# Graph network with softmax and two convolutions: the third one-hot of the counting stage made on ScalarE

## The chip, the cores and the metric

The kernel runs on one core of a Trainium2 chip. The core has a matrix engine (TensorE, PE in the profile, with its weight loads as PEld), VectorE (DVE), ScalarE (ACT), GpSimd (POOL) and SyncE (SP, which here only issues transfers). Each engine works through its own list of instructions, and the engines wait for each other by semaphores. The metric is the device time of one execution in microseconds (us); lower is better.

## What is computed

The input is a graph with 3125 nodes and 100000 edges (src, dst), sorted by dst. A first layer gives each edge a message from its 16 features, weighs the messages with a softmax over the edges that share a destination, and sums them per node. After a layer norm come two graph convolutions with a log-softmax behind them, and a second layer norm. The convolutions are what this change touches. Cut to that:

```python
agg = jax.ops.segment_sum(x[src], dst, num_segments=n_nodes)
h = (1.0 + eps) * x + agg
h = jax.nn.relu(h @ wa + ba) @ wb + bb
```

The neighbour sum is done twice, over the same edges.

## The kernel before

The kernel turns the neighbour sum into a matrix product. It first counts, for each pair of nodes, how many edges go from one to the other. That count matrix `cnt` is then used by both convolutions as a plain matmul operand. Making `cnt` is the **counting stage**, and it is the only stage that the change edits.

The destinations are cut into `NW` = 160 windows of `WIN` = 20 nodes. A window's counts are one PSUM bank of 128 x 500 numbers: the partition is the source's low 7 bits, the column ("key") is the destination within the window and the high bits of the source (20 x 25 = 500). Edges come in units of 128 edges, three units (`EU` = 3) to a step. There are `RT` = 420 steps, so 1260 units. How many steps a window has depends on the data: the table `win_iter` holds the bounds, and every window has at least one. The destinations are skewed, so the first windows have many steps and most of the later ones two.

For a unit, VectorE makes two one-hot matrices from one number per edge: `hot_lo` (128 x 128, a one where the column number equals the edge's low source bits, L1335) and `hot_key` (128 x 500, the same for the key, L1336). PE multiplies them (L725), which adds 128 edges to the window's counts. A window begins and ends with a matmul by zeros (L721, L726) that opens and closes the accumulation. ScalarE then copies the bank into `cnt` (L940, the eviction), and PE may use that bank again four windows later. Window 0 is also copied as numbers of full precision (L945), since its counts may be too large for the narrow type.

Each of the three units has one buffer of its own, `hot_lo[:, q]` and `hot_key[:, q]`. So VectorE may make unit q of a step only when PE has multiplied unit q of the step before. PE tells it with `hot_used`, one count per matmul, and VectorE tells PE with `hot_ready`, one count per `hot_key`.

Of the order: VectorE's 420 steps are written out one after the other in Python (`for r in range(RT)`), with no loop on the engine. PE and ScalarE run a loop of ten rounds of 16 windows. At the start of each round PE loads 17 window bounds from memory (`window_iters`, L310), and inside a window it loops over the window's steps. ScalarE before needs no bounds, since it acts once per window.

Of the kernel before, what the change touches and what calls it, by code (L numbers as in the profile page):

```python
# [15 lines left out]
F32 = mybir.dt.float32  # L16
BF16 = mybir.dt.bfloat16
FP16 = mybir.dt.float16
I32 = mybir.dt.int32
ALU = mybir.AluOpType  # L20
ACT = mybir.ActivationFunctionType
AX = mybir.AxisListType

P = 128
# [4 lines left out]
NT = -(-N // P)  # L29
# [11 lines left out]
WIN = 20  # L41
NW = NP // WIN
WG = 16
CW = WIN * NT
EU = 3
UNITS = -(-E // (EU * P))
RT = E // (EU * P) + NW
# [17 lines left out]
def ge(eng, sema, value):  # L65

    if not isinstance(value, int) or value > 0:
        eng.wait_ge(sema, value)


def program(nc, x, src, dst, ef, w_msg, b_msg, w_att, b_att, gin, out):
    with ExitStack() as ctx:
# [3 lines left out]
        def sb(name, shape, dt, at=ctx):  # L76
            return at.enter_context(nc.sbuf_tensor(name, shape, dt))

        def dram(name, shape, dt):
# [18 lines left out]
        bank = [quad[:, i, :] for i in range(4)] + [ctx.enter_context(nc.psum_tensor(f"bank{i}", [P, 512], F32)) for i in range(4, 8)]  # L98
# [7 lines left out]
        iota_lo = sb("iota_lo", [P, P], FP16)  # L106
# [9 lines left out]
        lo_r = sb("lo_r", [P, EU, RT], BF16)  # L116
# [104 lines left out]
        cnt = sb("cnt", [P, NT, NP], BF16, ginx)  # L221
# [7 lines left out]
        full = sb("full", [P, CW], F32, ginx)  # L229
# [4 lines left out]
        wins = ExitStack()  # L234
        hot_lo = sb("hot_lo", [P, EU, P], BF16, wins)
        hot_key = sb("hot_key", [P, EU, CW], BF16, wins)
        key_s = sb("key_s", [P, EU, RT], F32, wins)
        lo_s = sb("lo_s", [P, EU, RT], F32, wins)
        wins.close()
        convs = ExitStack()  # L240
        xs = sb("xs", [P, NT, 3, F], BF16, convs)
# [20 lines left out]
            max_kept, sums_kept, fence_in, scan_done, back_done, scans_ready, mc_done, node_max_turned,  # L262
            sub_done, wexp_done, wmul_done, own_done, node_ps, node_add, ln_var, ln_sd, x1_ready, hot_ready,
            hot_used, win_ps, win_ev, gin_in, xs_ready, conv_ps, conv_ev, xt_ps, xt_ev, hid_ps, hid_ev, map2,
            lsm_e, lsm_s, lsm_l, y_ready, out_done, zero_ready, x_zero, iters_bcast, units_ready, src_out, left_made, acc_zero,
            tile_hot_ready, step_owners, left_ready, left_or, left_out, left_past, any_ready, any_turned,
            flag_ready, zeros_out, left_in, left_ps, left_kept, sums_out, extra_in, agg_ready
        ) = [sem(n) for n in (
# [6 lines left out]
            "max_turned max_kept sums_kept fence_in scan_done back_done scans_ready mc_done node_max_turned "  # L275
            "sub_done wexp_done wmul_done own_done node_ps node_add ln_var ln_sd x1_ready hot_ready hot_used "
            "win_ps win_ev gin_in xs_ready conv_ps conv_ev xt_ps xt_ev hid_ps hid_ev map2 lsm_e lsm_s lsm_l "
            "y_ready out_done zero_ready x_zero iters_bcast units_ready src_out left_made acc_zero tile_hot_ready step_owners left_ready "
            "left_or left_out left_past any_ready any_turned flag_ready zeros_out left_in left_ps left_kept "
            "sums_out extra_in agg_ready").split()]  # L280
        ef_ld = [sem(f"ef_ld{i}") for i in range(2)]
# [22 lines left out]
        def dense_windows(eng):  # L304

            return eng.value_load(counts[0:1, 2:3], min_val=0, max_val=NW - 1) + 1

        def window_iters(engine, v):

            return nc.values_load_multi_w_load_instructions(win_iter[0:1, bass.ds(WG * v, WG + 1)], [engine], min_val=0,  # L310
                                                            max_val=RT)[1]
# [248 lines left out]
        def _(pe):  # L560
# [31 lines left out]
            for k in range(2):  # L592
                for q in range(EU):
                    for c in range(RC):
                        n = min(P, RT - c * P)
# [117 lines left out]
            def windows(v):  # L713

                iters = window_iters(mybir.EngineType.PE, v)
                for b in range(WG):
                    w = WG * v + b
                    ge(pe, win_ev, w - 3)
                    ge(pe, left_past, w - 3)
                    pe.nop(nofuse=True)  # L720
                    pe.matmul(bank[b % 4][:, 0:CW], zero_b[:, 0:P], zero_b[:, :], start=True, stop=False)  # L721
                    with pe.Fori(iters[b], iters[b + 1]) as r:
                        for q in range(EU):
                            pe.wait_ge(hot_ready, EU * r + q + 1)
                            pe.matmul(bank[b % 4][:, 0:CW], hot_lo[:, q, :], hot_key[:, q, :], start=False, stop=False).then_inc(hot_used, 1)  # L725
                    pe.matmul(bank[b % 4][:, 0:CW], zero_b[:, 0:P], zero_b[:, :], start=False, stop=True).then_inc(win_ps, 1)  # L726

            windows(0)
            with pe.Fori(1, NW // WG) as v:
                windows(v)  # L730
# [67 lines left out]
        def _(act):  # L798
# [132 lines left out]
            act.wait_ge(zero_ready, 1)  # L931
            hw = dense_windows(act)

            def windows(v):

                for b in range(WG):
                    w = WG * v + b
                    act.wait_ge(win_ps, w + 1)
                    act.nop(nofuse=True)
                    act.activation(cnt[:, :, bass.ds(w * WIN, WIN)],  # L940
                                   bank[b % 4][:, 0:CW].rearrange("p (n h) -> p h n", h=NT), ACT.Copy).then_inc(win_ev, 1)
                    with act.If(w < hw):
                        act.wait_ge(left_out, w * 16 + 16)
                        act.nop(nofuse=True)
                        act.activation(full[:, :], bank[b % 4][:, 0:CW], ACT.Copy).then_inc(left_ready, 1)  # L945
                        act.wait_ge(left_ready, w + 1)
                        act.nop(nofuse=True)
                    act.sem_inc(left_past, 1)

            windows(0)  # L950
            with act.Fori(1, NW // WG) as v:
                windows(v)

            for c in range(2):
                for q in range(NB + 1):
                    if q < NB:
                        k, n = c * NB + q, BLOCKS[q][1]
# [5 lines left out]
                    if q >= 1:  # L963
                        k, n = c * NB + q - 1, BLOCKS[q - 1][1]
# [11 lines left out]
        def _(dve):  # L976
            done = [0]

            def link(ins):
                done[0] += 1  # L980
                ins.then_inc(dve_step, 1)
                dve.wait_ge(dve_step, done[0])
# [340 lines left out]

            link(dve.tensor_copy(key_s[:, :, :], key_r[:, :, :]))
            link(dve.tensor_copy(lo_s[:, :, :], lo_r[:, :, :]))
            link(dve.memset(left_any[:, :], 0.0))
            dve.memset(zero_b[:, :], 0.0).then_inc(zero_ready, 1)
            dve.sem_inc(left_out, 16)
            dve.sem_inc(left_or, 1)
            hw = dense_windows(dve)  # L1330

            for r in range(RT):
                for q in range(EU):
                    ge(dve, hot_used, EU * (r - 1) + q + 1)
                    dve.tensor_scalar(hot_lo[:, q, :], iota_lo[:, :], lo_s[:, q, r:r + 1], None, ALU.is_equal)  # L1335
                    dve.tensor_scalar(hot_key[:, q, :], iota_key[:, :], key_s[:, q, r:r + 1], None,  # L1336
                                      ALU.is_equal).then_inc(hot_ready, 1)

# [83 lines left out]
```

## Time and profile before

| what | before |
|---|---|
| median of three runs | 3122.85 us (3116.11 to 3124.9) |
| the profiled execution, its own time | 3118.32 us |
| span of that execution (first to last instruction) | 3116.5 us |
| VectorE busy, share of the span | 77% |
| TensorE busy | 65% |
| ScalarE busy | 25% |
| GpSimd busy | 40%, all of it ahead of the counting stage |

The counting stage lies between 2346 and 2960 us of the span. Behind it are the two convolutions, to the end. In the rows below a time is in us from the start of the span unless it says ns, and a line like L725 is a line of the code printed above. In a row of a group of instructions, what stands behind the first bar is the busy time and the mean ns of one, and behind the second the idle time of the engine just before them with what ended it. Two instructions of one engine may overlap: a row gives each one's own duration, and the distance between two starts says how fast the engine takes them.

### The profile page before, as it was taken

The page shows a single profiled execution, that of the slowest core. Times are in us where ns is not written, and L with a number is a line of the kernel's source. Part 1 is how long each engine was busy: PE and PEld are TensorE (multiplying, and loading weights), DVE is VectorE, ACT ScalarE, POOL GpSimd, SP SyncE. Part 2 cuts the span into 40 slices and gives each one's busy share as a digit, 9 for nine tenths or more (in the row PEclk, how much of TensorE's full clock was granted, in tenths as well). Part 3 has the DMA queues.
Part 4 walks back from the last instruction along what each step waited for, and adds up shares of the span by engine and source line. Part 5 has one row for each costly group of instructions (what it writes and reads, how often), then busy time and mean ns, then how long its engine had stood idle before and what let it go on. Part 6 is the DMA issues. An engine that isn't in the chain of part 4 may idle for free.

```text
span 3116.5 us, 33890 instructions
## 1 busy us (share of the span) xinstructions
PE 2036.7 (65%) x6500; PEld 813.3 (26%) x6501; DVE 2393.3 (77%) x4667; ACT 766.5 (25%) x1167; POOL 1240.8 (40%) x1330
## 2 busy tenths in 40 slices
PE   0002777777777777777777760166637888787888
PEld 0001333333333333333333320022211222222233
DVE  3644878888888888888888859998899999888800
ACT  2130323232332323233233310133310011111212
POOL 4063777777777777777777730000000000000000
PEclk9999999999999999999999985599978999899987
DMA  3332111111111111111111120166620000000000
GB/s 132 128 125 67 44 46 49 46 51 43 51 48 46 49 46 51 45 50 48 46 51 49 46 89 0 51 187 182 184 86 4 1 1 0 0 0 0 0 1 3
DMA packets 85670, 167.14 MB, mean 54 GB/s; under 512 B 29980, under 2 KB 44905, under 8 KB 84446
## 3 DMA queue, kind: packets, MB, share of 16 engines
q1 hardware_dynamic: 44136, 103.71, 10.0%
q0 software_dynamic: 38352, 35.64, 6.0%
q10 hardware_dynamic: 3138, 27.34, 2.1%
q14 instruction: 33, 0.27, 0.0%
q8 instruction: 11, 0.18, 0.0%
HBM read 101.36 MB, written 66.13 MB: 54 GB/s over the span
## 4 chain that ended last, share of the span: by engine, by line
POOL 34%; issue 24%; PE 22%; DVE 11%; DMA 6%; DVEq 1%; POOLq 1%; SPq 1%; ACT 0%; ACTq 0%
POOL hb L534 29%; PE quad L725 12%; DMA md<-group_sums 4%; PE quad L763 3%; DVE mt L1239 2%; PE bank L693 2%; DVE hot_key L1336 1%; PE quad L721 1%; PE quad L726 1%; POOL srow L480 1%; POOL estc L516 1%; DVE md L1258 1%; DVE hot_lo L1335 1%; POOL er L505 1%; POOL idxi L530 1%
## 5 line engine op out<-in xcount | busy, mean ns | idle before, releaser
L534 POOL DMA_INDIRECT hb<-x_table,idxi x888 | 980.0, 1104 | 320.1 <-issue 236.8
L626 PE MATMUL bank<-em,identf 128*128 128x512 f32 x1776 | 948.0, 638 | 89.7 <-ACT spb L868 82.3
L1176 DVE TENSOR_TENSOR em<-quad,hb 128x1024 f32<-128x1024 f32 x444 | 524.8, 1219 | 287.9 <-DMA hb<-x_table,idxi 267.4
L725 PE MATMUL quad<-hot_key,hot_lo 128*128 128x500 bf16 x1260 | 459.8, 399 | 31.6 <-DVE hot_key L1336 1.2
L616 PE MATMUL quad<-wst,eft 100*128 100x512 bf16 x888 | 283.6, 424 | 293.7 <-DVE em L1176 293.5
L1336 DVE TENSOR_SCALAR hot_key<-iota_key,key_s 128x500 bf16<-128x500 f16 x1260 | 437.3, 347 | 0.0
L626 PEld LDWEIGHTS bank<-em,identf 128*128 128x128 f32 x1776 | 334.8, 203 | 357.3 <-issue 216.2
L1335 DVE TENSOR_SCALAR hot_lo<-iota_lo,lo_s 128x128 bf16<-128x128 f16 x1260 | 316.0, 251 | 75.1 <-PE quad L725 74.5
L857 ACT ACTIVATE em<-em 128x1024 f32<-128x1024 f32 x222 | 234.6, 1057 | 227.0 <-DVE em L1213 218.3
L1184 DVE TENSOR_TENSOR em<-em 128x1024 f32<-128x1024 f32 x222 | 270.4, 1218 | 0.0
L1213 DVE TENSOR_TENSOR em<-em,spb 128x1024 f32<-128x1024 f32 x222 | 262.1, 1222 | 3.8
L693 PE MATMUL bank<-md,own_hot 128*128 128x512 f32 x272 | 163.5, 685 | 100.0 <-DVE md L1258 99.9
L616 PEld LDWEIGHTS quad<-wst,eft 100*128 100x128 bf16 x888 | 81.7, 103 | 563.3 <-DVE em L1176 431.5
L940 ACT ACTIVATE cnt<-quad 128x500 f32 (+1 forms) x160 | 93.9, 587 | 519.7 <-PE quad L726 519.7
L725 PEld LDWEIGHTS quad<-hot_key,hot_lo 128*128 128x128 bf16 x1260 | 123.0, 98 | 350.5 <-DVE hot_key L1336 315.6
L852 ACT ACTIVATE eft<-bank 100x1024 bf16<-100x1024 bf16 x111 | 113.6, 1023 | 266.1 <-PE bank L607 260.4
L1202 DVE TENSOR_TENSOR mx<-mx,em 128x512 f32<-128x512 f32 x222 | 151.8, 684 | 0.1
L687 PE MATMUL quad<-identf,mc 128*128 128x128 f32 x272 | 54.8, 285 | 147.5 <-ACT mc L908 147.5
L847 ACT ACTIVATE blk<-empty 128x8 bf16 (+1 forms) x111 | 26.5, 238 | 490.9 <-DMA blk<-edge_rows,estc 490.9
L519 POOL DMA_INDIRECT blk<-edge_rows,estc x112 | 109.4, 977 | 86.7 <-POOL estc L516 85.3
L721 PE MATMUL quad<-zero_b 128*128 128x500 bf16 x160 | 63.3, 396 | 114.6 <-issue 114.6
L557 POOL MEMSET x_sb<- 128x400 f32 x1 | 0.4, 431 | 279.6 <-ACT mc L908 279.6
(264 smaller groups left out, 1819.0 us busy)
## 6 DMA issues: line engine op xcount, KB each, us to landing
md<-group_sums SPq DMA_DIRECT2D x136, 384.0 KB, 3.0
group_sums<-spb SPq DMA_DIRECT2D x111, 384.0 KB, 2.5
edge_rows<-rows ACTq DMA_DIRECT2D x8, 2490.2 KB
hb<-x_table,idxi POOLq DMA_INDIRECT x888, 2.4
ef_in<-in_edge_attr ACTq DMA_DIRECT2D x8, 781.2 KB
fence<-fence_d SPq DMA_DIRECT2D x1, 3840.2 KB, 11.4
blk<-edge_rows,estc POOLq DMA_INDIRECT x112, 3.1
srow<-dst_rows,found_i POOLq DMA_INDIRECT x25, 6.2
```

Of the source, the lines that this page charges most:

```text
L534: pool.indirect_dma_start(hb[:, b, j, :], None, x_table, bass.IndirectOffsetOnAxis(ap=idxi[:, b, j:j + 1], axis=0)).then_inc(h_in[b], 16)
L616: mm = pe.matmul(bank[j % 4][:, :], eft[:, b, j, :], wst[:, :], start=True, stop=True)
L626: mm = pe.matmul(bank[5][:, :], identf[:, :], em[:, b, j, :, :, :].rearrange("p i a o -> p (i a o)"), start=(j == 0), stop=(j == G - 1))
L693: pe.matmul(bank[4 + b][:, :], own_hot[:, b, :], md[:, b, C:3 * C], start=True, stop=True).then_inc(node_ps, 1)
L725: pe.matmul(bank[b % 4][:, 0:CW], hot_lo[:, q, :], hot_key[:, q, :], start=False, stop=False).then_inc(hot_used, 1)
L857: act.activation(scores(b, 4 * q, 4), scores(b, 4 * q, 4), ACT.Exp).then_inc(exp_done, 1)
L1176: dve.tensor_tensor(em[:, b, 2 * q:2 * q + 2, :, :, :].rearrange("p j i a o -> p (j i) (a o)"), quad[:, 2 * q % 4:2 * q % 4 + 2, :].rearra ...
L1184: dve.tensor_tensor(messages(b, 4 * q, 4), messages(b, 4 * q, 4), scores(b, 4 * q, 4), ALU.mult).then_inc(weighed, 1)
L1202: dve.tensor_tensor(halves, halves, scores(b, 4 + 2 * q, 2), ALU.max).then_inc(max_taken, 1)
L1213: dve.tensor_tensor(slots, slots, spb[:, b, 0:C].rearrange("p (i o) -> p i o", i=F).unsqueeze(1) .to_broadcast([P, 4, F, F]), ALU.subtract ...
L1335: dve.tensor_scalar(hot_lo[:, q, :], iota_lo[:, :], lo_s[:, q, r:r + 1], None, ALU.is_equal)
L1336: dve.tensor_scalar(hot_key[:, q, :], iota_key[:, :], key_s[:, q, r:r + 1], None, ALU.is_equal).then_inc(hot_ready, 1)
```

## The change

ScalarE gets a loop over each window's steps, of its own. In every step it makes the third unit's `hot_lo` with two activations: the square of (column number minus the edge's low bits) into a new tile `hot_sq`, and then Relu(1 - square), which is one where the two are equal and zero elsewhere. VectorE keeps `hot_lo` of the first two units and `hot_key` of all three. A new semaphore `lo_ready` counts ScalarE's steps: PE waits for it ahead of the third matmul of each step. The new semaphore `sq_done` holds the Relu back until the square is written. The Relu also waits until PE has multiplied all units of the step before. ScalarE now loads the 17 window bounds in each round too. Its eviction of a window comes one window later: behind the loop of the next window's steps. VectorE prepares two small tiles ahead of the stage (`minus_lo`, the negated low bits of the third unit, and `one_col`).

```diff
+                            if q == EU - 1:
+                                pe.wait_ge(lo_ready, r + 2)
                             pe.wait_ge(hot_ready, EU * r + q + 1)
                             pe.matmul(bank[b % 4][:, 0:CW], hot_lo[:, q, :], hot_key[:, q, :], start=False, stop=False).then_inc(hot_used, 1)
...
+            act.sem_inc(lo_ready, 1)
...
+            def windows(v, first=False):
+
+                iters = window_iters(mybir.EngineType.Activation, v)
                 for b in range(WG):
                     w = WG * v + b
...
+                    with act.Fori(iters[b], iters[b + 1]) as r:
+                        act.wait_ge(lo_ready, r + 1)
                         act.nop(nofuse=True)
...
+                        act.activation(hot_sq[:, :], iota_lo[:, :], ACT.Square, bias=minus_lo[:, bass.ds(r, 1)]).then_inc(sq_done, 1)
+                        act.wait_ge(sq_done, r + 1)
+                        act.wait_ge(hot_used, EU * r + EU)
+                        act.activation(hot_lo[:, EU - 1, :], hot_sq[:, :], ACT.Relu, bias=one_col[:, :], scale=-1.0).then_inc(lo_ready, 1)
+                    if b >= 1 or not first:
+                        keep_counts(w - 1, (b + 3) % 4)
...
+            keep_counts(NW - 1, 3)
...
+            link(dve.tensor_scalar(minus_lo[:, :], lo_r[:, EU - 1, :], -1.0, None, ALU.mult))
+            link(dve.memset(one_col[:, :], 1.0))
+            dve.sem_inc(hot_used, EU)
...
-                    ge(dve, hot_used, EU * (r - 1) + q + 1)
-                    dve.tensor_scalar(hot_lo[:, q, :], iota_lo[:, :], lo_s[:, q, r:r + 1], None, ALU.is_equal)
+                    dve.wait_ge(hot_used, EU * r + q + 1)
+                    if q < EU - 1:
+                        dve.tensor_scalar(hot_lo[:, q, :], iota_lo[:, :], lo_s[:, q, r:r + 1], None, ALU.is_equal)
```

`keep_counts(w, b)` holds the old body of ScalarE's window loop, unchanged: wait for the closed bank, copy it into `cnt`, and for the windows that need it copy it in full precision.

ScalarE's instructions for one window inside the loop of rounds, before. ISA is an instruction on registers, and the names in brackets are the semaphores that the row waits for:

```order
L940 ISA [waits win_ps]
L940 ACTIVATE cnt<-quad 128x25x20
L942 COMPARE_AND_BRANCH
L943 ISA
L945 ACTIVATE full<-quad 128x500 [waits left_out]
L942 UNCONDITIONAL_BRANCH [waits left_ready]
L938 REGISTER_ALU
```

The same place with the change, one window (lines here are of the changed code; L945 is now the eviction):

```order
L960 UNCONDITIONAL_BRANCH
L960 ISA
L963 ISA [waits lo_ready]
L963 ACTIVATE hot_sq<-iota_lo,minus_lo 128x128
L965 ISA [waits sq_done]
L966 ACTIVATE hot_lo<-hot_sq,one_col 128x128 [waits hot_used]
L960 REGISTER_ALU
L960 COMPARE_AND_BRANCH
L943 REGISTER_ALU
L945 ISA [waits win_ps]
L945 ACTIVATE cnt<-quad 128x25x20
L947 COMPARE_AND_BRANCH
```

The rows from L960 ISA to L960 COMPARE_AND_BRANCH repeat once for each step; the eviction has moved behind them.

PE's loop over a window's steps, before:

```order
L722 ISA
L725 MATMUL quad<-hot_key,hot_lo 128x500 [waits hot_ready]
L724 REGISTER_ALU
L725 MATMUL quad<-hot_key,hot_lo 128x500 [waits hot_ready]
L724 REGISTER_ALU
L725 MATMUL quad<-hot_key,hot_lo 128x500 [waits hot_ready]
L722 REGISTER_ALU
L722 COMPARE_AND_BRANCH
```

And with the change:

```order
L725 ISA
L730 MATMUL quad<-hot_key,hot_lo 128x500 [waits hot_ready]
L729 REGISTER_ALU
L730 MATMUL quad<-hot_key,hot_lo 128x500 [waits hot_ready]
L728 REGISTER_ALU
L729 REGISTER_ALU [waits lo_ready]
L730 MATMUL quad<-hot_key,hot_lo 128x500 [waits hot_ready]
```

One register instruction with a wait for ScalarE now stands ahead of the third matmul.

## Rows read from the trace of the kernel before

**Rows 1.** The page, busy time of each engine, share of the span, instructions:

```profile
PE 2036.7 (65%) x6500; PEld 813.3 (26%) x6501; DVE 2393.3 (77%) x4667; ACT 766.5 (25%) x1167; POOL 1240.8 (40%) x1330
```

**Rows 2.** Groups of instructions of the counting stage, 2346 to 2960 us:

```profile
L725 PE MATMUL quad<-hot_key,hot_lo 128*128 128x500 bf16 x1260 | 459.8, 399 | 31.6 <-DVE hot_key L1336 1.2
L1336 DVE TENSOR_SCALAR hot_key<-iota_key,key_s 128x500 bf16<-128x500 f16 x1260 | 437.3, 347 | 0.0
L1335 DVE TENSOR_SCALAR hot_lo<-iota_lo,lo_s 128x128 bf16<-128x128 f16 x1260 | 316.0, 251 | 75.1 <-PE quad L725 74.5 <-issue 0.5
...
L940 ACT ACTIVATE cnt<-quad 128x500 f32 (+1 forms) x160 | 93.9, 587 | 519.7 <-PE quad L726 519.7
L721 PE MATMUL quad<-zero_b 128*128 128x500 bf16 x160 | 63.3, 396 | 114.6 <-issue 114.6
```

**Rows 3.** Waits, same stretch: who waited for whom, total us, times, longest us:

```profile
ACT cnt L940 <- PE quad L726: 519.7, 160, 38.4
PEld quad L725 <- DVE hot_key L1336: 315.6, 961, 0.7
...
DVE hot_lo L1335 <- PE quad L725: 74.5, 18, 7.2
```

**Rows 4.** Timeline around the end of a window: start us, duration us, engine:

```profile
2502.35 0.24 DVE L1335 TENSOR_SCALAR hot_lo<-iota_lo,lo_s 128x128 bf16<-128x128 f16 x1
...
2502.52 0.34 DVE L1336 TENSOR_SCALAR hot_key<-iota_key,key_s 128x500 bf16<-128x500 f16 x1
...
2502.72 0.38 PE L726 MATMUL quad<-zero_b 128*128 128x500 bf16 x1
2502.78 0.24 DVE L1335 TENSOR_SCALAR hot_lo<-iota_lo,lo_s 128x128 bf16<-128x128 f16 x1
...
2502.95 0.37 PE L721 MATMUL quad<-zero_b 128*128 128x500 bf16 x1
...
2503.27 0.59 ACT L940 ACTIVATE cnt<-quad 128x500 f32 x1 [3.17 <-PE quad L726]
...
2503.62 0.25 DVE L1335 TENSOR_SCALAR hot_lo<-iota_lo,lo_s 128x128 bf16<-128x128 f16 x1
```

**Rows 5.** Timeline across a new round of 16 windows:

```profile
2667.57 0.38 PE L726 MATMUL quad<-zero_b 128*128 128x500 bf16 x1
...
2674.99 2.71 PE L725 MATMUL quad<-hot_key,hot_lo 128*128 128x500 bf16 x6
...
2675.66 0.25 DVE L1335 TENSOR_SCALAR hot_lo<-iota_lo,lo_s 128x128 bf16<-128x128 f16 x1 [7.10 <-PE quad L725]
```

**Rows 6.** PE's L725 by rounds of 16 windows: stretch, length, busy (count), granted clock:

```profile
2346.00:2484.00 138.00, 110.75 (x297) 28.52 (x297) 0.96 0.01 3
...
2617.00:2675.00 58.00, 42.45 (x118) 11.55 (x119) 0.91 0.00 0
```

**Rows 7.** ScalarE's activations in the whole span, by line and shape:

```profile
L857 ACT ACTIVATE em<-em 128x1024 f32<-128x1024 f32 x222 | 234.6, 1057 | 227.0 <-DVE em L1213 218.3
...
L912 ACT ACTIVATE md<-md 128x256 f32<-128x256 f32 x136 | 56.7, 417 | 124.2 <-DVE md L1252 124.2
...
L967 ACT ACTIVATE ut<-bank,gba 16x512 f32<-16x512 f32 x12 | 8.1, 678 | 29.4 <-PE bank L775 29.4
...
L960 ACT ACTIVATE xt<-quad 16x512 f32<-16x512 f32 x12 | 7.0, 581 | 15.4 <-PE quad L758 15.2
...
L967 ACT ACTIVATE ut<-bank,gba 16x128 f32<-16x128 f32 x2 | 0.7, 357 | 5.3 <-PE bank L775 5.3
...
L960 ACT ACTIVATE xt<-quad 16x128 f32<-16x128 f32 x2 | 0.5, 249 | 0.0
```

**Rows 8.** Timeline, two activations of ScalarE back to back, behind window 0:

```profile
2380.87 0.59 ACT L940 ACTIVATE cnt<-quad 128x500 bf16<-128x500 f32 x1 [38.36 <-PE quad L726]
...
2381.36 0.58 ACT L945 ACTIVATE full<-quad 128x500 f32<-128x500 f32 x1
```

**Rows 9.** Timeline near the end, one hand-over from ScalarE to VectorE:

```profile
3106.20 0.23 ACT L971 ACTIVATE st<-st 128x25 f32<-128x25 f32 x1
...
3106.46 0.57 DVE L1398 TENSOR_TENSOR hn<-hn,st 128x400 f32<-128x400 f32 x1 [0.97 <-ACT st L971]
```

**Rows 10.** Timeline, one of VectorE's conversions ahead of the stage:

```profile
2344.46 0.82 DVE L1325 CAST lo_s<-lo_r 128x1260 f32<-128x1260 bf16 x1
```

More of the change, by code:

```diff
@@ L238, in program @@
         lo_s = sb("lo_s", [P, EU, RT], F32, wins)
+        minus_lo = sb("minus_lo", [P, RT], F32, wins)
+        hot_sq = sb("hot_sq", [P, P], BF16, wins)
+        one_col = sb("one_col", [P, 1], F32, wins)
         wins.close()
@@ L264, in program @@
             hot_used, win_ps, win_ev, gin_in, xs_ready, conv_ps, conv_ev, xt_ps, xt_ev, hid_ps, hid_ev, map2,
-            lsm_e, lsm_s, lsm_l, y_ready, out_done, zero_ready, x_zero, iters_bcast, units_ready, src_out, left_made, acc_zero,
+            lsm_e, lsm_s, lsm_l, y_ready, out_done, zero_ready, x_zero, iters_bcast, units_ready, src_out, lo_ready, sq_done, left_made, acc_zero,
             tile_hot_ready, step_owners, left_ready, left_or, left_out, left_past, any_ready, any_turned,
@@ L277, in program @@
             "win_ps win_ev gin_in xs_ready conv_ps conv_ev xt_ps xt_ev hid_ps hid_ev map2 lsm_e lsm_s lsm_l "
-            "y_ready out_done zero_ready x_zero iters_bcast units_ready src_out left_made acc_zero tile_hot_ready step_owners left_ready "
+            "y_ready out_done zero_ready x_zero iters_bcast units_ready src_out lo_ready sq_done left_made acc_zero tile_hot_ready step_owners left_ready "
             "left_or left_out left_past any_ready any_turned flag_ready zeros_out left_in left_ps left_kept "
@@ L932, in _, with keep_counts @@
             hw = dense_windows(act)
-            def windows(v):
+            act.sem_inc(lo_ready, 1)
+            def keep_counts(w, b):
+                act.wait_ge(win_ps, w + 1)
+                act.nop(nofuse=True)
+                act.activation(cnt[:, :, bass.ds(w * WIN, WIN)],
+                                   bank[b % 4][:, 0:CW].rearrange("p (n h) -> p h n", h=NT), ACT.Copy).then_inc(win_ev, 1)
+                with act.If(w < hw):
+                    act.wait_ge(left_out, w * 16 + 16)
+                    act.nop(nofuse=True)
+                    act.activation(full[:, :], bank[b % 4][:, 0:CW], ACT.Copy).then_inc(left_ready, 1)
+                    act.wait_ge(left_ready, w + 1)
+                    act.nop(nofuse=True)
+                act.sem_inc(left_past, 1)
@@ L936, in windows @@
+            def windows(v, first=False):
+                iters = window_iters(mybir.EngineType.Activation, v)
                 for b in range(WG):
                     w = WG * v + b
[L938 to L943, printed above, removed]
-                        act.nop(nofuse=True)
-                        act.activation(full[:, :], bank[b % 4][:, 0:CW], ACT.Copy).then_inc(left_ready, 1)
-                        act.wait_ge(left_ready, w + 1)
-                        act.nop(nofuse=True)
@@ L948, in windows @@
-                    act.sem_inc(left_past, 1)
-            windows(0)
+                    with act.Fori(iters[b], iters[b + 1]) as r:
+                        act.wait_ge(lo_ready, r + 1)
+                        act.nop(nofuse=True)
+                        act.activation(hot_sq[:, :], iota_lo[:, :], ACT.Square, bias=minus_lo[:, bass.ds(r, 1)]).then_inc(sq_done, 1)
+                        act.wait_ge(sq_done, r + 1)
+                        act.wait_ge(hot_used, EU * r + EU)
+                        act.activation(hot_lo[:, EU - 1, :], hot_sq[:, :], ACT.Relu, bias=one_col[:, :], scale=-1.0).then_inc(lo_ready, 1)
@@ L951, in _ @@
+                    if b >= 1 or not first:
+                        keep_counts(w - 1, (b + 3) % 4)
+            windows(0, True)
             with act.Fori(1, NW // WG) as v:
                 windows(v)
+            keep_counts(NW - 1, 3)
             for c in range(2):
```

## The prediction, made before the change was run

> **What bounds the kernel now.** I read the page's first part, then the groups of the counting stage, then its waits, then the timeline of single steps. VectorE is busy 77% of the span [rows 1], but only the 614 us of the counting stage matter here. There VectorE has 1260 pairs of one-hots to make [rows 2], and its only idle time is 75.1 us in front of `hot_lo`, nearly all of it waiting for PE. PE in turn waits 961 times for `hot_key` [rows 3], and ScalarE is busy 94 us and idles the rest. So VectorE sets the pace, except at a few places where PE does.
>
> The pace is a distance between starts, since VectorE's instructions overlap. In [rows 4] a `hot_lo` starts at 2502.35, its `hot_key` at 2502.52 and the next `hot_lo` at 2502.78; three units later one starts at 2503.62. So a `hot_lo` takes 0.165 us of the engine, a `hot_key` 0.26, and a step of three units (2503.62 - 2502.35) 1.27 us. 420 steps make 533 us. With the 75 us of waiting that is 608, and the stage is explained.
>
> The 75 us are the rounds. Each of the ten rounds of 16 windows begins with PE loading its bounds: PE's last matmul of a round starts at 2667.57, the first multiplying one of the next at 2674.99, and VectorE stands still for 7.10 us [rows 5]. The change leaves that as it is.
>
> **What it removes.** One `hot_lo` of each step: 420 x 0.165 = 69 us of VectorE's time. A step then costs VectorE 1.27 - 0.165 = 1.105 us. PE could follow: two of its matmuls start 0.23 us apart when nothing holds them (2502.72 and 2502.95 in [rows 4]), which is 0.7 us for a step. If nothing else were late, the stage would lose all 69 us.
>
> **What it adds on ScalarE in each step.** A ring: Square, a semaphore, Relu, a semaphore, the next Square. Nothing in it overlaps, because the Relu waits for the Square's write and the next Square for the Relu.
>
> - The two activations. No row has one of 128 columns from SBUF with a bias per partition. Without such a bias, 1024 columns take 1057 ns and 256 take 417 [rows 7], so 0.833 ns a column, and 128 would take 310. What the bias adds is read where Relu with a bias (L967) stands beside a copy without one (L960), both from PSUM: 357 - 249 = 108 ns at 128 columns, 678 - 581 = 97 at 512 [rows 7]. I take 310 + 97 = 407 ns for each. The ends are 357, the measured Relu of that width, and 418.
> - The way from the Relu's end to the next Square: a wait, a register instruction for the bias's address, the activation. The eviction before has the same three rows, and it starts 0.17 us after the closing matmul's end (2502.72 + 0.38 = 3.10, then 2503.27) [rows 4]. I take 0.17. The loop's own branch runs while the 0.4 us of the Relu are under way.
> - The way from the Square to the Relu has one register instruction and no separate wait. It lies between the 0.03 us of a bare hand-over (3106.20 + 0.23, then 3106.46) [rows 9] and 0.17. I take 0.12, nearer to the second.
>
> The ring is 2 x 0.407 + 0.17 + 0.12 = 1.104 us a step. That is VectorE's new 1.105: **the two are level**, and ScalarE has no slack within a step. The ends are 2 x 0.357 + 0.17 + 0.03 = 0.91 and 2 x 0.418 + 0.17 + 0.17 = 1.18. The other ring, from Relu to PE's third matmul and back to the next Relu, is 0.41 + about 0.1 + 0.38 + 0.03 = 0.92 us [rows 4, 9], so PE's new wait is not the longest way as long as the clock is high.
>
> **What it adds at each window's end.** The eviction (587 ns, [rows 2]) used to lie beside VectorE's work. Now it stands in ScalarE's queue between the last Relu of one window and the first Square of the next, and VectorE is only one step ahead, so it soon stops too. Its register instructions run under the Relu. Two activations in a row start 0.49 us apart (2380.87 and 2381.36) [rows 8], though the first one lasts 0.59. So the next Square comes about 0.5 us after the Relu instead of 0.17. With a little for the next loop's entry I take 0.35 us a window. The ends are 0.31 and the whole 0.59. Of 160 windows, nine begin a round behind PE's load and one begins the stage; there ScalarE loads its own 17 bounds while PE loads the same, and I take that as hidden. If it were not, the Square and the Relu would come late nine times, some 9 us. The rest is 150 x 0.35 = 52.5 us, and with the ring level with VectorE nothing makes it good.
>
> **The rest.** `minus_lo` and `one_col` stand ahead of the stage on VectorE's own path: a third of the 0.82 us conversion [rows 10] and a short write with their hand-overs, 0.6 us. The last eviction is where it was. VectorE's new wait ahead of `hot_key` replaces the one ahead of `hot_lo`, with the next step's one-hots queued behind it and PE waiting for these.
>
> **The sum.** 420 x 1.105 + 52.5 = 517 against 533, so 16.4 us less, and 0.6 back: 15.8. The profiled execution of 3118.3 would take 3102.5; on the median of 3122.85, 4.5 us above it, that is **3107 us**. The gain comes from the windows with many steps. The first 16 windows have 297 / 3 = 99 steps, about six each, against 118 / 3 / 16, about 2.5, in the fourth round [rows 6]: a window of two steps saves 0.33 and pays 0.35.
>
> **A rule that speaks on this.** By [rows 7] and the sum above I price one activation at 407 ns. The Trainium skill, page "ScalarE: Activation LUTs", section "What ACT_TABLE_LOAD costs", gives 280 ns + 0.833 ns a column for an activation with a bias pointer, which is 387 ns here; no row shows that shape. By it the ring would be 1.064 and the time about 3088. The same page's "Rules for kernel authors" tells to use VectorE and not ScalarE for plain arithmetic such as Relu. By the rows that holds for the work itself, two activations of 0.407 for one `hot_lo` of 0.165, and what the change counts on is only that ScalarE is idle.
>
> **Rivals.**
>
> - *Shorter ring.* If the activations take 357 ns as the Relu row does, the ring is 1.004. The first 99 steps then go at VectorE's 1.105 and take 109 us. The other 321 steps in 144 windows, 135 of them paying, take 321 x 1.004 + 135 x 0.35 = 370. Together 479, 54 less than 533, so 3069; with activations of 0.38 us, about 3084. For it: the one row of a Relu of that width. Against: it reads PSUM, and a copy of that width from PSUM is 60 ns below the 310 of SBUF [rows 7].
> - *Longer ring, slower.* Above 1.105 each 0.01 us of the ring costs 4.2 us, so the change turns to a loss from 1.143 us a step, 0.04 above my sum. At 1.20, within 0.02 of the upper end, it is 40 us more than forecast: 3147. The place is ScalarE between `lo_ready` and the Relu; VectorE then waits for PE in every step, and PE for ScalarE. For it: five terms, each of which could only be read from another place, and no row with two dependent activations. Against: each term is at or near the upper of its two ends.
> - *No change.* With a window's end at 0.45 instead of 0.35, the eviction half overlapped, 15 us go and the time is 3122. It is then as if nothing were done: VectorE's share falls, and its wait rises by as much.
> - *PE at its low clock.* Behind each round's pause the granted clock halves, which the mean of 0.91 shows [rows 6], and six matmuls take 2.71 us [rows 5], 0.42 from start to start. If ScalarE's stops kept PE there all the time, a step would take 1.25 and a window's two zero matmuls 0.83: 420 x 1.25 + 160 x 0.83 = 658, so about 3245. Against: before, PE was busy half of the time with pauses in every unit and the clock came back each time.
>
> **How the numbers follow.** What a measurement of this kernel can tell from no change is about 0.3%, 9.4 us. The forecast (a gain of 9.4 to 30 us, 3093 to 3113) gets 0.37, the shorter ring 0.20, no change 0.20, the longer ring 0.20, the low clock 0.03. So faster has 0.57, same 0.20, slower 0.23. Both ends of all unknowns at once (ring 0.91, or ring 1.18 with 0.59 a window) would give 3062 and 3172; that all lie at one end is unlikely. The range from 3075 to 3150 leaves out the far part of the shorter ring (0.08) and of the longer, with the low clock (0.10).
>
> **What the profile after would show.** Right: Square and Relu at about 0.41 us each, one Relu every 1.10 to 1.11 us inside the first windows, the first Square of a window 0.5 us behind the eviction's start, VectorE's wait for PE risen from 75 to about 125 us, and the stage 16 us shorter. Wrong: Relus closer than 1.05 or farther than 1.14 us apart; VectorE's wait unchanged (then ScalarE is not the bound); PE's mean clock below 0.85 in the stage; or ScalarE's load of the bounds ending behind PE's.

## The result and the profile after

The change makes the kernel faster. Its median is 3086.42 us (3079.96 to 3090.59, five runs) against 3121.57 us (3110.75 to 3124.9) for the kernel before in the same session: a ratio of **0.9904**, with a 95% interval from 0.9889 to 0.9919, some 30 us. The forecast was 3107. The sign and the range hold; the gain of 15.8 us was about half of what came. The two profiled executions took 3118.32 and 3088.45 us, so the traces can be compared directly: 29.9 us less.

Where the 29.9 us lie is read off the multiplying matmuls of the counting stage, from the start of the first to the start of the last:

| part of the span | before | after | difference |
|---|---|---|---|
| ahead of the first one | 2352.8 | 2352.3 | -0.5 |
| first round of 16 windows (99 steps) | 124.9 | 112.5 | -12.4 |
| the other nine rounds (321 steps) | 408.5 | 394.6 | -13.9 |
| the nine pauses between rounds | 68.9 | 68.6 | -0.3 |
| behind the last one (convolutions) | 161.4 | 158.6 | -2.8 |

The stage gave 26.6 us where the sum said 16.4. The first line of the page, and the groups of the stage after, in the same columns as [rows 1] and [rows 2] (line numbers are of the changed code):

```profile
PE 1990.7 (64%) x6500; PEld 812.1 (26%) x6501; DVE 2346.3 (76%) x4249; ACT 1086.0 (35%) x2007; POOL 1239.2 (40%) x1330
```

```profile
L730 PE MATMUL quad<-hot_key,hot_lo 128*128 128x500 bf16 x1260 | 419.7, 396 | 42.5 <-DVE hot_key L1361 4.8 <-ACT hot_lo L966 2.9
L1361 DVE TENSOR_SCALAR hot_key<-iota_key,key_s 128x500 bf16<-128x500 f16 x1260 | 399.1, 345 | 0.6 <-PE quad L730 0.6
L1360 DVE TENSOR_SCALAR hot_lo<-iota_lo,lo_s 128x128 bf16<-128x128 f16 x840 | 210.4, 250 | 92.7 <-PE quad L730 78.3 <-issue 0.5
L966 ACT ACTIVATE hot_lo<-hot_sq,one_col 128x128 bf16<-128x128 bf16 x420 | 168.6, 401 | 68.4 <-PE quad L730 23.4
L963 ACT ACTIVATE hot_sq<-iota_lo,minus_lo 128x128 bf16<-128x128 f16 x420 | 168.5, 401 | 104.6 <-issue 59.7 <-ACT hot_lo L966 44.3 <-ACT full L950 0.4
...
L945 ACT ACTIVATE cnt<-quad 128x500 f32 (+1 forms) x160 | 93.6, 585 | 0.9 <-PE quad L731 0.3 <-issue 0.2
```

The eviction used to wait 519.7 us [rows 2]; now it waits 0.9, so ScalarE always arrives late at it. Both new activations take 401 ns. The reader should notice what these rows do not show: no line says that VectorE waits for ScalarE, since PE stands between them, and PE's own wait for ScalarE is 2.9 us. The bound is seen only in distances between starts. ScalarE's timeline in a window of three steps of the second round (start, duration, and the idle time with its releaser):

```profile
2501.10 0.40 ACT L963 ACTIVATE hot_sq<-iota_lo,minus_lo 128x128 bf16<-128x128 f16 x1
2501.62 0.40 ACT L966 ACTIVATE hot_lo<-hot_sq,one_col 128x128 bf16<-128x128 bf16 x1
2502.19 0.40 ACT L963 ACTIVATE hot_sq<-iota_lo,minus_lo 128x128 bf16<-128x128 f16 x1 [0.17 <-ACT hot_lo L966]
2502.70 0.40 ACT L966 ACTIVATE hot_lo<-hot_sq,one_col 128x128 bf16<-128x128 bf16 x1
...
2503.79 0.40 ACT L966 ACTIVATE hot_lo<-hot_sq,one_col 128x128 bf16<-128x128 bf16 x1
2504.15 0.59 ACT L945 ACTIVATE cnt<-quad 128x500 f32 x1
2504.67 0.40 ACT L963 ACTIVATE hot_sq<-iota_lo,minus_lo 128x128 bf16<-128x128 f16 x1
```

From Square to Square is 1.086 us (2501.10 to 2502.19): 0.515 to the Relu and 0.571 back. At the window's end the next Square comes 0.88 us behind the Relu (2503.79 to 2504.67), which is 0.31 more than 0.571. And this is the end of a window in the first round:

```profile
2432.08 0.40 ACT L966 ACTIVATE hot_lo<-hot_sq,one_col 128x128 bf16<-128x128 bf16 x1
2432.39 0.57 ACT L945 ACTIVATE cnt<-quad 128x500 bf16<-128x500 f32 x1
2432.86 0.39 ACT L963 ACTIVATE hot_sq<-iota_lo,minus_lo 128x128 bf16<-128x128 f16 x1
```

There it is 0.78 us, 0.20 more than in a step. The first round is written outside the loop of rounds, its window numbers are constants, and the two register instructions that make the eviction's address are missing from ScalarE's list.

The pitch of a window (us between the opening zero matmuls of a window and the next; medians; the first two and the last window of each round left out) shows what bounds which window. The last column counts the windows.

| steps | before | forecast, 1.104 n + 0.35 | after | constant bias | no ScalarE | windows |
|---|---|---|---|---|---|---|
| 1 | 1.28 | 1.45 | 1.39 | 1.39 | 1.14 | 6 |
| 2 | 2.53 | 2.56 | 2.49 | 2.36 | 2.33 | 79 |
| 3 | 3.80 | 3.66 | 3.57 | 3.43 | 3.44 | 31 |
| 4 | 5.07 | 4.77 | 4.54 | 4.51 | 4.52 | 7 |
| 5 | 6.33 | 5.87 | 5.62 | 5.62 | 5.62 | 4 |

Up to three steps, after follows ScalarE: 1.086 n + 0.31 gives 1.40, 2.48 and 3.57. At four and five steps it stands within 0.02 of the column of a kernel without ScalarE's work (below), and so do the single windows of six and seven steps, so ScalarE costs next to nothing there. The one window of eight steps is an exception (9.82 against 8.95): ahead of its first Square stands the eviction of window 0 with its second copy, and that Square starts 1.77 us behind the last Relu instead of 0.78.

### The profile page after: what moved, and what is told of

It is laid out like the page before. It is cut to its first block, busy times and chain, and to the rows that moved or that the text cites. A ratio compares the mean times of both kernels' runs of the same rounds, so it can differ in the third digit from the quotient of the medians.

```text
span 3086.6 us, 37763 instructions
## 1 busy us (share of the span) xinstructions
PE 1990.7 (64%) x6500; PEld 812.1 (26%) x6501; DVE 2346.3 (76%) x4249; ACT 1086.0 (35%) x2007; POOL 1239.2 (40%) x1330
## 4 chain that ended last, share of the span: by engine, by line
POOL 34%; issue 26%; PE 12%; DVE 10%; DMA 7%; ACT 6%; ACTq 2%; DVEq 1%; POOLq 1%; SPq 1%
POOL hb L537 30%; PE quad L730 4%; DMA md<-group_sums 4%; ACT hot_sq L963 3%; PE quad L768 3%; ACT hot_lo L966 2%; DVE mt L1260 2%; PE bank L696 2%; POOL srow L483 1%; DVE hot_key L1361 1%; POOL estc L519 1%; DVE md L1279 1%; POOL er L508 1%; POOL idxi L533 1%; POOL group_table L500 1%
## 5 line engine op out<-in xcount | busy, mean ns | idle before, releaser
L730 PE MATMUL quad<-hot_key,hot_lo 128*128 128x500 bf16 x1260 | 419.7, 396 | 42.5 <-DVE hot_key L1361 4.8
L1361 DVE TENSOR_SCALAR hot_key<-iota_key,key_s 128x500 bf16<-128x500 f16 x1260 | 399.1, 345 | 0.6 <-PE quad L730 0.6
L1360 DVE TENSOR_SCALAR hot_lo<-iota_lo,lo_s 128x128 bf16<-128x128 f16 x840 | 210.4, 250 | 92.7 <-PE quad L730 78.3
L963 ACT ACTIVATE hot_sq<-iota_lo,minus_lo 128x128 bf16<-128x128 f16 x420 | 168.5, 401 | 104.6 <-issue 59.7
L966 ACT ACTIVATE hot_lo<-hot_sq,one_col 128x128 bf16<-128x128 bf16 x420 | 168.6, 401 | 68.4 <-PE quad L730 23.4
```

Of the source, the lines that this page charges most:

```text
L963: act.activation(hot_sq[:, :], iota_lo[:, :], ACT.Square, bias=minus_lo[:, bass.ds(r, 1)]).then_inc(sq_done, 1)
L966: act.activation(hot_lo[:, EU - 1, :], hot_sq[:, :], ACT.Relu, bias=one_col[:, :], scale=-1.0).then_inc(lo_ready, 1)
```

## The experiments

My theory, R: **ScalarE's ring and its window end** set the pace of the short windows. Against it stood the possibility that the removed `hot_lo` alone sets the time and ScalarE is hidden, and that something on PE or VectorE costs the rest.

**A constant as the Relu's bias.** It reads no bias column.

```diff
-act.activation(hot_lo[:, EU - 1, :], hot_sq[:, :], ACT.Relu, bias=one_col[:, :], scale=-1.0).then_inc(lo_ready, 1)
+act.activation(hot_lo[:, EU - 1, :], hot_sq[:, :], ACT.Relu, bias=1.0, scale=-1.0).then_inc(lo_ready, 1)
```

> The changed kernel with one edit: the Relu's bias is the constant 1.0 in the instruction and not a column of memory, so each Relu should take about 0.30 us and not 0.40. Theory R (ScalarE's ring of Square and Relu sets the pace of most windows): the ring falls from 1.086 to about 0.99 us a step, a two-step window from 2.49 to 2.29, a three-step one from 3.57 to VectorE's 3.32, and the whole by about 30 us, to 3057. Theory V (VectorE's 1.105 us a step sets the pace, and ScalarE's lateness is mostly hidden): less than 6 us, 3081 to 3087.

3083.68 us, ratio 0.9884 (0.9867 to 0.9901). The stage is 15.9 us shorter than after, half of R's figure. The whole time alone would not have told R from V: 3083.68 lies inside V's 3081 to 3087, since in this execution the part ahead of the stage was 5.7 us and the part behind it 4.9 us longer than in after. The stage, which alone has the edit, decides it. The Relu's group and ScalarE's timeline around the end of a window:

```profile
L966 ACT ACTIVATE hot_lo<-hot_sq 128x128 bf16<-128x128 bf16 x420 | 130.0, 309 | 76.8 <-PE quad L730 39.8
```

```profile
2717.21 0.31 ACT L966 ACTIVATE hot_lo<-hot_sq 128x128 bf16<-128x128 bf16 x1
2717.57 0.59 ACT L945 ACTIVATE cnt<-quad 128x500 f32 x1
2718.09 0.40 ACT L963 ACTIVATE hot_sq<-iota_lo,minus_lo 128x128 bf16<-128x128 f16 x1
```

The Relu fell from 401 to 309 ns, and the ring with it to 0.995. But from the Relu to the eviction it is still 0.36 us, and 0.52 from there to the Square: the window end did not shrink with the activation. The stretch is set by ScalarE's list of register, branch and wait instructions, not by the Relu's length, so it now costs 0.40 beside a ring of 0.995. The rest of R's figure was lost where ScalarE stopped being the bound: at three steps and more the pitches are those without ScalarE.

**A second copy ahead of each eviction.** It lengthens ScalarE's window end and nothing else.

```diff
...
+act.activation(again[:, :], bank[b % 4][:, 0:CW], ACT.Copy).then_inc(again_done, 1)
+act.wait_ge(again_done, w + 1)
+act.nop(nofuse=True)
```

> The changed kernel with a second copy of each window's bank (to a tile that nobody reads) on ScalarE ahead of the eviction, which waits for it: 0.58 + 0.17 us more in ScalarE's queue between one window's last Relu and the next one's first Square. Theory R (the eviction's place between two rings is on the path): 150 windows x 0.75 us = 112 us more, about 3198. Theory V: hidden beside VectorE's work of a window, less than 15 us, below 3102.

3213.12 us, ratio 1.0312 (1.0294 to 1.0329), the stage 116.7 us longer than after: R. The two copies with their wait:

```profile
2722.33 0.57 ACT L947 ACTIVATE again<-quad 128x500 bf16<-128x500 f32 x1
2723.07 0.59 ACT L950 ACTIVATE cnt<-quad 128x500 f32 x1 [0.17 <-ACT again L947]
```

The eviction moved back by 0.74 us (2722.33 to 2723.07). For 150 windows that makes 111 us, close to the 112 expected and the 116.7 measured.

**A longer Square.** It works on 256 columns instead of 128, and the Relu uses the first half.

```diff
-act.activation(hot_sq[:, :], iota_lo[:, :], ACT.Square, bias=minus_lo[:, bass.ds(r, 1)]).then_inc(sq_done, 1)
+act.activation(hot_sq[:, :], iota_key[:, 0:2 * P], ACT.Square, bias=minus_lo[:, bass.ds(r, 1)]).then_inc(sq_done, 1)
...
```

> The changed kernel with a Square of 256 columns (of which the Relu uses the first 128): 0.107 us more in ScalarE's ring, nothing else. Theory R: ring 1.19 us, two-step windows 2.70, three-step ones 3.89; 420 x 0.107 = 45 us more, a little less where VectorE was the later one before: 3126 to 3132. Theory V: below 10 us more.

3133.44 us, ratio 1.0050 (1.0034 to 1.0065), the stage 40.0 us longer than after, near R's 45 or a little less and far from V's 10; the whole time is 1.4 us above the interval that R gave. The Square took 507 ns instead of 401:

```profile
L963 ACT ACTIVATE hot_sq<-iota_key,minus_lo 128x256 bf16<-128x256 f16 x420 | 213.1, 507 | 104.6 <-issue 59.7 <-ACT hot_lo L966 44.3 <-ACT full L950 0.4
```

So 0.106 us a step turn this change into a loss.

**No one-hot on ScalarE.** Its loops and PE's new wait are gone.

```diff
-                            if q == EU - 1:
-                                pe.wait_ge(lo_ready, r + 2)
...
-                    with act.Fori(iters[b], iters[b + 1]) as r:
...
+            link(dve.memset(hot_lo[:, EU - 1, :], 0.0))
```

> The changed kernel without ScalarE's one-hots and loops (the third hot_lo is left at zero, so that third of the counts is left out) and without PE's wait for them; VectorE's work is as in the changed kernel. Both theories: VectorE's 1.105 us a step alone, two-step windows 2.21 us and three-step ones 3.32, the stage 69 us below the kernel before: about 3052. The distance from the changed kernel (3086) is then what ScalarE's lateness still costs: about 34 us by theory R; by theory V it is below 10, and this run lies at 3077 or above.

3072.92 us, ratio 0.9848 (0.9828 to 0.9868): **the 3052 of both theories was missed by 21 us**. The stage fell by 44.9 us against before, not by the 69 us that the forecast gave it if nothing else were late. Against after it is 18.3 us shorter: that is what ScalarE's lateness costs, about half of R's 34 and more than V's 10. Per step VectorE does what the forecast took (the median from one step's first `hot_lo` to the next one's is 1.104 us), but each window adds about 0.1, which before does not have (1.267 n fits it at every n).

**The whole thing again on another chip.**

> The kernel before once more, for its trace on the same chip as the three beside it. Between PE's first and last multiplying matmul of the counting stage 602 us as before (within 1); what lies ahead of it and behind it may differ by some us from execution to execution. If the part of the gain that lies outside the stage (some 3 to 8 us) were the change's, it would come again against the next run; if it is spread of single executions, it will not have the same size.

> The changed kernel once more, on the same chip: stage 576 us (within 1), so 26 to 27 us less than before; the whole 0.85 to 0.95% faster than the kernel before by theory R (the stage's 26.6 us alone), 1.1% if the rest belongs to the change too.

The kernel before measured 0.9995 of itself (0.9984 to 1.0006), the change 0.9921 (0.9908 to 0.9934), 24.6 us by the interval's middle. That is 0.79%, a little below the 0.85 to 0.95% expected. The stage of before came out at 600.7 us and not at 602 within 1, that of the change at 575.8 as expected, so it gave 24.9 us. The medians of the window pitches agree with the first pair's within 0.01. What lies outside the stage came again, 7.3 us here and 3.3 in the first pair: 2.8 us behind the stage both times, the rest ahead of it. About 25 to 30 us is what the change is worth, and a difference of 5 us in the total between sessions should not be explained.

**The eviction back in its own window**, where it stood before the change, behind the window's own steps.

```diff
-                    if b >= 1 or not first:
-                        keep_counts(w - 1, (b + 3) % 4)
+                    keep_counts(w, b)
```

> The changed kernel with ScalarE's eviction back at its old place, behind the window's own steps, so that ScalarE waits for PE's closing matmul ahead of the next window's first Square. From the last Relu: 0.1 to PE's third matmul, 0.27 to the closing one, 0.38 for it and 0.17 to the eviction, about 0.95 us later than in the changed kernel. Theory R: 150 x 0.95 = 142 us more, about 3225. Theory V: ScalarE catches up within the next window, less than 30 us more.

3246.33 us, ratio 1.0408 (1.0390 to 1.0427), the stage 152.7 us longer than after, where R gave 142 and V less than 30. ScalarE then stands still until the bank is closed:

```profile
2723.63 0.40 ACT L966 ACTIVATE hot_lo<-hot_sq,one_col 128x128 bf16<-128x128 bf16 x1 [0.77 <-PE quad L730]
2725.43 0.59 ACT L945 ACTIVATE cnt<-quad 128x500 f32 x1 [1.40 <-PE quad L731]
2725.96 0.40 ACT L963 ACTIVATE hot_sq<-iota_lo,minus_lo 128x128 bf16<-128x128 f16 x1
```

The line that delays each eviction by a window is what makes the change pay at all.

**A short closing matmul.** The question left was the 0.1 us a window without ScalarE. PE's closing zero matmul writes 25 columns instead of 500, here on top of the constant bias, and then in the kernel without ScalarE's one-hots.

```diff
-pe.matmul(bank[b % 4][:, 0:CW], zero_b[:, 0:P], zero_b[:, :], start=False, stop=True).then_inc(win_ps, 1)
+pe.matmul(bank[b % 4][:, 0:NT], zero_b[:, 0:P], zero_b[:, 0:NT], start=False, stop=True).then_inc(win_ps, 1)
```

> The run with the constant bias (a1), with the closing matmul by zeros cut from 500 to 25 columns. Theory P: in a1 the windows with two and three steps (2.36 and 3.43 us) are held by PE, which multiplies by zeros twice between two windows while VectorE has only one buffer a unit; about 0.16 us less of PE a window brings them to 2.30 and 3.32, and the stage from 560 to about 549. Theory Q: PE's zeros are not what holds them: no change beyond 2 us.

> The run without ScalarE's one-hots (a3; a third of the counts is left out) with the closing matmul by zeros cut from 500 to 25 columns. There is no ScalarE ring in it. Theory P (PE's two matmuls by zeros between windows hold VectorE, which has one buffer a unit): windows of two and three steps fall from 2.33 and 3.44 us towards VectorE's 2.21 and 3.32, to about 2.25 and 3.36, five-step ones from 5.62 to 5.54 as in b3, and the stage from 557 to about 546. Theory Q (the 0.1 us a window is not PE's zeros): two-step windows stay at 2.33, the stage within 2 us.

The whole kernel takes 3078.68 us, ratio 0.9863 (0.9847 to 0.9879), its stage 2.3 us less than with the constant bias alone. Without ScalarE it is 3071.19 us, ratio 0.9832 (0.9811 to 0.9853), the stage 7.1 less than with the long closing matmul. Both expectations of 11 us failed. In the first round the pitches fell by 0.05 to 0.09 us, at three steps as at six. In the rounds of the loop those of two and three steps stayed (2.37 and 3.44, and 2.33 and 3.43 without ScalarE). Of the 7.1 us, 4.6 lie in the first two windows behind the pauses, which begin at the low clock (granted 0.50), so this part is no price of an ordinary change of window. The kernel without ScalarE, at a change of window in the loop:

```profile
2725.83 0.65 PE L728 MATMUL quad<-hot_key,hot_lo 128*128 128x500 bf16 x2
...
2726.31 0.18 PE L729 MATMUL quad<-zero_b 128*128 128x25 bf16 x1
...
2726.53 0.37 PE L724 MATMUL quad<-zero_b 128*128 128x500 bf16 x1
2726.53 0.60 DVE L1352 TENSOR_SCALAR hot_key<-iota_key,key_s 128x500 bf16<-128x500 f16 x2
...
2726.75 0.83 PE L728 MATMUL quad<-hot_key,hot_lo 128*128 128x500 bf16 x3
2727.17 0.25 DVE L1351 TENSOR_SCALAR hot_lo<-iota_lo,lo_s 128x128 bf16<-128x128 f16 x1
```

PE's last multiplying matmul of the window starts at 2726.09 and the first of the next at 2726.75, 0.66 us later. VectorE's `hot_lo` for the window's second step needs that first matmul's end (2726.75 + 0.38 = 2727.13) and starts at 2727.17. By VectorE's own pace, 0.26 us behind the second of the two `hot_key` (it starts at 2726.53 + 0.60 - 0.34 = 2726.79), it would start at 2727.05: it is about 0.1 late. In the first round the same distance is 0.56 us, and 0.65 with the long closing matmul. In the loop it is 0.67 with the long one and 0.66 with the short one. So the wait for a free bank, with its register instruction, came under suspicion.

**One wait for two windows.** PE waits for free banks at every second window, for two at once.

```diff
-                    ge(pe, win_ev, w - 3)
-                    ge(pe, left_past, w - 3)
-                    pe.nop(nofuse=True)
+                    if b % 2 == 0:
+                        ge(pe, win_ev, w - 2)
+                        ge(pe, left_past, w - 2)
+                        pe.nop(nofuse=True)
```

> The kernel without ScalarE's one-hots and with the short closing matmul (a third of the counts is left out, as before), and in it PE waits for a free bank only at every second window, for two at once; the wait and its register instruction are gone from the other windows. Theory I: in the rounds that run as a loop, VectorE's 0.1 us a window is PE's change of window. Its last multiplying matmul of a window and the first of the next start 0.66 us apart there (2726.09 and 2726.75 in the kernel without the pairs) and 0.56 us in the first round, where the wait needs no register instruction; VectorE's hot_lo waits for the end of the first multiplying matmul (2726.75 + 0.38, and it starts at 2727.17). Then windows opened without the wait take 0.08 to 0.1 us less (2.23 to 2.26 for two steps), those opened with it stay at 2.33, and the stage falls from 550 to 541 to 545 us. Theory J: the 0.1 us has another source on VectorE's own side. Then the pitches of both kinds of window stay at 2.33 and 3.43, and the stage at 550 us within 2.

> The whole kernel with the constant bias and the short closing matmul, and the same pairs. By theory I two-step windows, where ScalarE's ring with its window end (2 x 0.995 + 0.40 = 2.39) is the bound, stay at 2.37; three-step windows (ring 3.39, now 3.43) gain up to 0.04 every second time: the stage falls from 557.5 by 0 to 2 us, the time from 3079 by as much. By theory J nothing moves.

Without ScalarE: 3060.43 us, ratio 0.9813 (0.9796 to 0.9829), and the stage is 544.1 us, 6.3 less, as theory I expected. Two changes of window, the first with the wait and the second without, in which the opening matmul starts 0.23 and 0.03 us behind the closing one:

```profile
2716.38 0.18 PE L730 MATMUL quad<-zero_b 128*128 128x25 bf16 x1
...
2716.61 0.37 PE L725 MATMUL quad<-zero_b 128*128 128x500 bf16 x1
...
2718.71 0.18 PE L730 MATMUL quad<-zero_b 128*128 128x25 bf16 x1
...
2718.74 0.37 PE L725 MATMUL quad<-zero_b 128*128 128x500 bf16 x1
```

From the last multiplying matmul of a window to the first of the next it is now 0.47 us where the wait is gone and 0.67 where it stays (medians). Two windows of two steps take 2.14 + 2.40 = 4.54 us instead of 2 x 2.33 = 4.66. My figure for the single window was wrong (the one with the wait rose to 2.40, the other fell by 0.19), the sum of both was right. So **PE's change of window** is behind the 0.1 us: taking the wait out of every second window gave back 0.06 us a window of the 0.12 above VectorE's own 2.21. What makes the other 0.06 no run shows; that it is the rest of the same change of window is likely. Before, with a step 0.16 us longer, VectorE does not feel it.

The whole kernel with pairs takes 3074.48 us, ratio 0.9857 (0.9841 to 0.9874), with a stage of 557.7 us against 557.5 without: no gain, which both theories allowed. ScalarE's ring with its window end (2 x 0.995 + 0.40 = 2.39) holds the two-step windows: in pairs they take (2.18 + 2.58) / 2 = 2.38. This kernel and the one with the short closing matmul are the fastest complete ones, 42 us below before. Their intervals don't tell them apart, nor clearly from the constant bias alone.

## Why the prediction was right in its sign and half in its size

- **VectorE's part held.** 1.105 us a step was forecast; the kernel without ScalarE's work shows 1.104.
- **The activations** were taken at 407 ns each and took 401. The wait from Relu to Square (0.17) was right, the way from Square to Relu was 0.115 instead of 0.12. The ring is 1.086, not 1.104. The ring was therefore not level with VectorE but 0.02 us shorter. The Trainium skill, page "ScalarE: Activation LUTs", section "What ACT_TABLE_LOAD costs", gives a formula by which this activation would take an estimated 387 ns. The measured 401 lies nearer to the rows' 407. That its 3088 us came close to the result is no support for it, nor are the 3084 us of the rival with the shorter ring: both rest on activations of 380 to 387 ns, which no run showed, and the gain came from other terms.
- **The window end** was 0.31 us, the lower of my two ends, instead of 0.35; in the first round 0.20. My row for it was two activations one behind the other [rows 8], but what sets it is ScalarE's other instructions.
- **The step that failed** is the size of what ScalarE adds: a ring of 1.104 us, "level" with VectorE, and 0.35 us at each window's end that "nothing makes good". The runs show a ring of 1.086 and a window end of 0.31 us in the loop. In its nine rounds these two terms make 321 steps x 0.018 + 135 windows x 0.04 = 11.2 us more than the 5.7 of my own terms (321 x 0.165 - 135 x 0.35). That would be 16.9; 13.9 came. Of the 3 us missing, 2.7 lie in the last windows of the rounds, which are measured only to their last matmul, without a whole last step. In the first round the window end costs 0.20, some 0.09 of which is lost to PE's change of window with or without ScalarE, and 0.02 a step makes good the rest at five or six steps. That round gained 12.4 us; my terms give 99 x 0.165 - 15 x 0.35 = 11.1.
- **A term put at nothing** worked the other way. "PE could follow" counted PE's steps and not its change of window. Without any one-hot on ScalarE the stage lost 44.9 us and not 69, so some 24 us stay without ScalarE's doing. Its lateness costs 18.3 us more, where the forecast put 52.5 on its window ends. The two errors have opposite signs, and that the first round came out so near is in part luck: there ScalarE costs 1.6 us instead of 15 x 0.35 = 5.3, and 2.3 us of 99 x 0.165 stay without it.
- "A window of two steps saves 0.33 and pays 0.35" was the wrong side of zero: it gains 0.04 (2.53 to 2.49), 79 times over.
- **VectorE's wait** was to rise from 75 to 125 us. What the row puts down to PE is 78.3, and all idle time in front of `hot_lo` is 92.7 (75.1 before). This sign was badly chosen: a `hot_lo` and its `hot_key` together are busy 0.25 + 0.35 us and start every 0.42, so a delay of less than about 0.18 us leaves no idle time that a row could show. The lateness is in the pitches.
- **The bounds** loaded by ScalarE were hidden, as forecast: the pauses are 7.5 to 7.7 us in both kernels. PE's granted clock in the stage is 0.93 in both, so the rival of the low clock did not come.
- **Outside the sum** lie 2.8 us behind the stage. They came in both pairs of profiles (161.36 and 158.56, 161.33 and 158.55 us), with the same instructions. Behind the last counting matmul PE has little to do at first (three matmuls in 3.5 us, then the four of the first row below), and the granted clock is 0.50 from 5.3 to 15.6 us behind it in before and from 3.5 to 13.8 in after, so in after less of PE's dense work falls into that stretch. Stretches of before and of after (length, busy time with count of PE, PEld, DVE, ACT, POOL, then the granted clock):

```profile
2960.50:2965.50 5.00, 0.64 (x4) 0.38 (x4) 3.70 (x8) 0.00 (x0) 0.00 (x0) 0.50 0.01 3
2965.50:2970.70 5.20, 5.20 (x14) 1.96 (x13) 0.00 (x0) 0.59 (x1) 0.00 (x0) 0.50 0.00 0
2970.70:2975.10 4.40, 4.40 (x23) 1.95 (x21) 0.00 (x0) 1.12 (x2) 0.00 (x0) 1.00 0.00 0
```

```profile
2933.40:2938.40 5.00, 0.79 (x4) 0.37 (x4) 3.55 (x8) 0.00 (x0) 0.00 (x0) 0.50 0.00 2
2938.40:2941.80 3.40, 3.40 (x10) 1.30 (x9) 0.00 (x0) 0.59 (x1) 0.00 (x0) 0.50 0.00 0
2941.80:2948.00 6.20, 6.20 (x31) 2.84 (x30) 0.00 (x0) 1.12 (x2) 0.00 (x0) 1.00 0.01 3
```

Before has 14 dense matmuls at the low clock (1.2 GHz), after 10. The same matmul behind them starts 33.0 us behind the last counting one in before and 32.0 in after, so this stretch explains 1.0 of the 2.8 us. The rest comes behind it, where the low stretches lie at other places in the two kernels: in all, the clock is at its low level for 64.0 us of the tail in before and for 59.6 in after. Where the first stretch begins does not decide the sum: in the kernel without ScalarE and with the short closing matmul it begins at 3.5 us too, and the tail takes 163.3. Over the 13 profiles of this study the tail lies between 158.6 and 164.5 us, so a kernel with another stage length may win or lose these few us for no reason of its own.

## What to carry to other kernels

When work moves to an idle engine, look for the ring it then stands in (own result, semaphore, next start) and compare its length with the pace of the old bound, short loops apart from long ones: the price per step and the price per window fall on different windows. Count the register, branch and wait instructions at the edge of a loop as a term of their own, and look whether some iterations are written out with constants. Then ask what the shortened engine will run into next, here PE's change of window: with nothing left on ScalarE, some 24 of the 69 us that VectorE could have saved did not come, and shortening that change brought 13.4 of them back, 4.6 of these in windows at the low clock.

## What the runs showed of the hardware

- A bias from a column instead of a constant cost ScalarE 92 ns an activation of 128 columns (401 against 309).
- On ScalarE the edge of a loop took 0.88 us from the start of one activation to that of the second one behind it, whether the first lasted 401 or 309 ns, and 0.78 (0.74 with 309 ns) where two register instructions were missing.
- On PE a change of window (two zero matmuls, branch, waits) took 0.66 us between multiplying matmuls. Cutting the closing matmul from 500 to 25 columns took 0.01 off where a wait with a register instruction stood behind it, and 0.09 where the wait was on a constant; leaving out the wait with its register instruction took 0.2.
